# Attention kernel over 32 graphs: the turned LayerNorm 2 tile evacuated by VectorE, gelu as a step of each batch, new order tables

**Profile.** One profiled execution on the slowest core, in us unless ns is written; L12 is line 12 of the kernel. 1 busy time (PEld: TensorE's weight loads), 2 busy tenths in 40 slices (PEclk: granted clock), 3 DMA queues, 4 the chain that ended last, 5 costly groups with the idle time before them and its releaser, 6 DMA issues.

```text
span 647.5 us, 13998 instructions; the slowest of 8 cores (640.0 to 647.5 us)
## 1 busy us (share of the span) xinstructions
PE 572.3 (88%) x4438; PEld 454.9 (70%) x4438; DVE 402.6 (62%) x1662; ACT 453.2 (70%) x1211; POOL 230.0 (36%) x451
## 2 busy tenths in 40 slices
PE   5999899899999999999999999999763976899994
PEld 4899797677777777777777777777552434777993
DVE  4512644777777887877877877857544445834335
ACT  1443477888899898998998998998633924446552
POOL 1311543446445436436446446435431004110001
PEclk9999999999999999999999999999987896988877
DMA  7940000001001101101101101000000000000001
GB/s 194 328 134 2 0 3 2 19 16 34 21 16 33 29 7 34 35 3 33 34 1 34 35 1 34 2 2 3 2 1 0 0 1 0 2 0 2 0 1 32
DMA packets 14007, 18.27 MB, mean 28 GB/s; under 512 B 880, under 2 KB 10864, under 8 KB 13296
## 3 DMA queue, kind: packets, MB, share of 16 engines
q1 hardware_dynamic: 13936, 17.40, 9.4%
HBM read 16.87 MB, written 0.52 MB: 27 GB/s over the span
## 4 chain that ended last, share of the span: by engine, by line
PE 33%; ACT 25%; issue 9%; DVE 9%; POOL 2%; DVEq 0%; ACTq 0%; POOLq 0%
ACT Ex L633 14%; PE bank L1079 7%; PE bank L998 5%; PE bank L899 4%; PE bank L863 4%; ACT L670 3%; ACT hT L670 3%; ACT L673 3%; PE bank L982 2%; PE bank L885 2%; PE bank L886 2%; PE bank L908 1%; PE bank L940 1%; DVE bn L1231 1%; PE bank L938 1%
## 5 line engine op out<-in xcount | busy, mean ns | idle before, releaser
L1280 DVE CUSTOM_DVE_ANT_0 bank<-bank,MaskBias 128x256 f32<-128x256 f32 x256 | 101.3, 454 | 35.2 <-PE bank L899 35.2
L633 ACT ACTIVATE Ex<-bank,nmax 128x256 f32<-128x256 f32 x256 | 118.8, 482 | 4.3 <-DVE nmax L1280 4.3
L908 PE MATMUL bank<-ident,Ex 128*128 128x128 f32 x512 | 70.3, 276 | 12.7 <-ACT Ex L633 12.7
L494 POOL TENSOR_TENSOR rs<-ve,nhalf 128x2 f32<-128x2 f32 x104 | 74.2, 714 | 8.2
L908 PEld LDWEIGHTS bank<-ident,Ex 128*128 128x128 f32 x512 | 57.4, 141 | 20.9 <-ACT Ex L633 19.4
L646 ACT ACTIVATE PTs<-bank 128x512 f32<-128x512 f32 x128 | 66.5, 632 | 1.4 <-PE bank L803 1.4
L633 ACT ACTIVATION_READ_ACCUMULATOR Ex<-bank,nmax 128x1 f32 x256 | 55.3, 216 | 0.0
L493 POOL TENSOR_TENSOR ve<-mv,eps 128x2 f32<-128x2 f32 x104 | 20.6, 198 | 88.3 <-DVE mv L1234 87.3
L863 PE MATMUL bank<-AhT,Xn 128*128 128x256 f32 x128 | 36.8, 410 | 8.0 <-POOL Xn L542 8.0
L1079 PE MATMUL bank<-Hall,Wih 128*128 128x128 f32 (+3 forms) x144 | 40.1, 434 | 2.1 <-DVE Hall L1451 2.1
L504 POOL TENSOR_TENSOR rs<-ve,nhalf 128x2 f32<-128x2 f32 x32 | 22.2, 695 | 51.6 <-DVE ve L1256 51.6
(11 more groups left out here) (238 smaller groups left out, 1415.6 us busy)
## 6 DMA issues: line engine op xcount, KB each, us to landing
Tring<-in_xT SPq DMA_DIRECT2D x16, 256.0 KB, 3.1
Xring<-in_x SPq DMA_DIRECT2D x16, 256.0 KB, 4.3
Hall<-in_xT SPq DMA_DIRECT2D x1, 2048.0 KB, 18.5
weights<-in_weights SPq DMA_DIRECT2D x1, 1152.0 KB, 13.2
Hall<-in_xT SPq DMA_DIRECT2D x1, 1024.0 KB, 14.6
Wih<-in_L_gnn_WihT SPq DMA_DIRECT2D x1, 1024.0 KB, 20.6
Whh<-in_L_gnn_WhhT SPq DMA_DIRECT2D x1, 1024.0 KB, 23.9
Hall<-in_xT SPq DMA_DIRECT2D x1, 768.0 KB, 11.3
```

The costliest lines, as they stand in the source:

```text
L494: return g.tensor_tensor(out_, tmp, nhalf[:, 0:n_], ALU.pow)
L633: e = a.activation(Ex[h][:, j, :], Hd[h][:, j * N:(j + 1) * N], ACT.Exp, scale=-1.0, bias=nmax[:, h, j:j + 1], accum_out=rsum[par][:, h, j ...
L908: mm = pt.transpose(Hd[h][:, k * N + j * P:k * N + (j + 1) * P], Ex[h][:, j, k * P:(k + 1) * P], ident[:])
L1280: e = d.tensor_tensor_reduce(o, o, MaskBias[:, j, :], -1.0, LARGEST, ALU.add, ALU.min, nmax[:, h, j:j + 1])
```

**Old kernel.**

| what | us |
|---|---|
| time, median of 3 runs | 646.59 |
| the profiled execution's own time | 649.52 |
| its span on the slowest core (cores 640.0 to 647.5) | 647.5 |
| PE busy (TensorE matmul) | 572.3 (88%) |
| ACT busy (ScalarE) | 453.2 (70%) |
| DVE busy (VectorE) | 402.6 (62%) |
| POOL busy (GpSimd) | 230.0 (36%) |

**Task.**

```python
h  = relu(layernorm((L_norm @ x) @ Wc + bc, g1, be1));  x1 = h + x
q, k, v = heads(x1 @ Wq), heads(x1 @ Wk), heads(x1 @ Wv)          # 4 heads of 32
attn = softmax(where(adjacency > 0, q @ k.T / sqrt(32), -1e9))
o  = (attn @ v) @ Wo + bo
x2 = layernorm(x1 + o, g2, be2)
m  = gelu(x2 @ W1 + b1) @ W2 + b2
x  = layernorm(x + layernorm(x2 + m, g3, be3))
# layer L1: A_hat @ x, then @ W1.T, a batch norm over all 32 graphs, relu, @ W2.T, batch norm ...
```

**Patch.** The tile x2T (the normalised x2, turned, times g2 plus be2) is written out of its PSUM bank by VectorE (step e2, tensor_scalar with a multiply and an add) and no longer by ScalarE (step x2t, an activation). The gelu of a pair of batches, one ScalarE step that waited for both, becomes one step for each batch; the table loads for Gelu and Exp are called for only where the ScalarE order passes between gelu and the softmax steps. hT gets four tiles and x2T eight. All order tables are new (those of POOL and of the late start work are left out below).

```diff
@@ -72,28 +72,29 @@
 ORDER_A = {
-    "PE": [("P0", -5), ("w2", -8), ("w2", -7), ("P2", -5), ("qk", -3), ("l1", -10), ("S", -4), ("x2t", -6),
-        ("PV", -5), ("agg", -8), ("P2", -4), ("P1", -4), ("v", -3), ("l1", -9), ("x1t", -2), ("P0", -4),
-        ("P3", -4), ("wo", -5), ("qk", -2), ("S", -3), ("agg", -7), ("w1", -6), ("x2t", -5), ("PV", -4),
-        ("v", -2), ("w1", -5), ("x1t", -1), ("wo", -4), ("P1", -3), ("P3", -3)],
-    "ACT": [("P1", -4), ("qk", -2), ("l1", -9), ("agg", -7), ("S1", -3), ("x2t", -5), ("S3", -3), ("S0", -3),
-        ("R", -4), ("v", -2), ("gelu", -6), ("x1t", -1), ("S2", -3), ("P1", -3), ("P3", -3), ("P0", -3),
-        ("P2", -3), ("qk", -1), ("l1", -8), ("x2t", -4), ("S2", -2), ("S1", -2), ("agg", -6), ("R", -3),
-        ("S0", -2), ("v", -1), ("S3", -2), ("x1t", 0), ("P0", -2), ("P2", -2), ("P3", -2)],
-    "DVE": [("u4", -9), ("st4", -9), ("rec", -6), ("oT", -7), ("u1", -2), ("st1", -2), ("st2", -7), ("S1", -5),
-        ("n2", -7), ("S3", -5), ("S0", -5), ("z1", -2), ("u1", -1), ("bnH", -16), ("st1", -1), ("oT", -6),
-        ("S2", -5), ("bnH", -15), ("st2", -6), ("z1", -1), ("n2", -6), ("st3", -8), ("t4", -8), ("rec", -5),
-        ("u4", -8), ("st4", -8), ("st3", -7), ("S2", -4), ("S1", -4), ("S0", -4), ("t4", -7), ("S3", -4)],
...
+    "PE": [("l1", -9), ("v", -3), ("P2", -4), ("P0", -4), ("x1t", -2), ("P1", -4), ("wo", -5), ("P3", -4),
+        ("qk", -2), ("S", -3), ("agg", -7), ("PV", -4), ("x2t", -5), ("w1", -6), ("v", -2), ("w1", -5),
+        ("wo", -4), ("x1t", -1), ("w2", -6), ("P1", -3), ("P3", -3), ("w2", -5), ("P0", -3), ("l1", -8),
+        ("P2", -3), ("qk", -1), ("S", -2), ("x2t", -4), ("PV", -3), ("agg", -6)],
+    "ACT": [("S1", -4), ("R", -5), ("S2", -4), ("agg", -8), ("S0", -4), ("v", -3), ("S3", -4), ("x1t", -2),
+        ("P0", -4), ("P1", -4), ("P2", -4), ("P3", -4), ("l1", -9), ("qk", -2), ("S1", -3), ("agg", -7),
+        ("S3", -3), ("R", -4), ("gelu", -6), ("v", -2), ("gelu", -5), ("x1t", -1), ("S0", -3), ("S2", -3),
+        ("P1", -3), ("P3", -3), ("P0", -3), ("P2", -3), ("qk", -1), ("l1", -8)],
+    "DVE": [("rec", -6), ("bnH", -12), ("z1", -3), ("st2", -7), ("u1", -1), ("n2", -7), ("S1", -5), ("S3", -5),
+        ("st1", -1), ("z1", -2), ("e2", -7), ("bnH", -11), ("oT", -6), ("S2", -5), ("S0", -5), ("st2", -6),
+        ("u1", 0), ("st3", -8), ("t4", -8), ("n2", -6), ("u4", -8), ("st3", -7), ("st4", -8), ("t4", -7),
+        ("rec", -5), ("u4", -7), ("S1", -4), ("e2", -6), ("S2", -4), ("S0", -4), ("st4", -7), ("S3", -4),
+        ("oT", -5), ("st1", 0)],
...
@@ -227,7 +228,7 @@
         rs = [sb(f"rs{k}", [P, J]) for k in range(NLN)]
         bnE, mvE, veE, rsE = ([sb(f"{n}{s}", [P, SB * J] + k) for s in range(STREAMS)] for n, k in
                               [("bnE", [6]), ("mvE", [2]), ("veE", []), ("rsE", [])])
-        scratch = sb("scratch", [P, 1])
+        scratch = sb("scratch", [P, 2 * B])
         bnH = sb("bnH", [P, HC, B // 2, 6])
         mvH, veH, rsH, scH, shH = (sb(n, [P, HC, k]) for n, k in
                                    [("mvH", 2), ("veH", 1), ("rsH", 1), ("scH", 1), ("shH", 1)])
@@ -283,8 +284,8 @@
         Rs = sb("Rs", [P, N], scope=sa)
         oT = sb("oT", [P, N], scope=sa)
         n2 = [tiles(f"n2_{i}") for i in range(2)]
-        x2T = [sb(f"x2T{i}", [P, N], scope=sa) for i in range(KEPT)]
-        hT = [sb(f"hT{i}", [P, HC, N], scope=sa) for i in range(2)]
+        x2T = [sb(f"x2T{i}", [P, N], scope=sa) for i in range(2 * KEPT)]
+        hT = [sb(f"hT{i}", [P, HC, N], scope=sa) for i in range(KEPT)]
         n3, xb3 = tiles("n3"), tiles("xb3")
         Xn = [tiles(f"Xn{i}") for i in range(2)]
         aggT = [sb(f"aggT{i}", [P, N], scope=sa) for i in range(2)]
@@ -339,10 +340,10 @@
         xin_in = [sem(f"xin_in{i}") for i in range(RING)]
         pe = sems("pe", ["x1t", "qk", "v", "PV", "wo", "x2t", "w1", "w2", "agg", "l1", "S"])
         pe_P = [sem(f"pe_P{h}") for h in range(HEADS)]
-        act = sems("act", ["x1t", "qk", "v", "R", "x2t", "gelu", "agg", "l1"])
+        act = sems("act", ["x1t", "qk", "v", "R", "gelu", "agg", "l1"])
         act_exp = [sem(f"act_exp{h}") for h in range(HEADS)]
         act_PT = [sem(f"act_PT{h}") for h in range(HEADS)]
-        dve = sems("dve", ["st1", "z1", "rinv", "oT", "st2", "n2", "st3", "t4", "u4", "st4", "bnH"])
+        dve = sems("dve", ["e2", "st1", "z1", "rinv", "oT", "st2", "n2", "st3", "t4", "u4", "st4", "bnH"])
         dve_max = [sem(f"dve_max{h}") for h in range(HEADS)]
         pool = sems("pool", ["rs1", "x1", "rs2", "rs3", "xb3", "xn", "rs4", "save"])
@@ -411,7 +412,7 @@
             return Ob if k < EARLY else Wb[0]
-        HB_FREED = {"x1t": act["x1t"], "qk": act["qk"], "v": act["v"], "x2t": act["x2t"], "agg": act["agg"]}
+        HB_FREED = {"x1t": act["x1t"], "qk": act["qk"], "v": act["v"], "x2t": dve["e2"], "agg": act["agg"]}
         WB_FREED = {"w1": act["gelu"], "w2": dve["t4"], "l1": act["l1"]}
         block = ctx.enter_context(nc.Block())
@@ -604,6 +605,10 @@
                 evacuate_pre(y, u)
             a.wait_ge(s_const, 16 * NLOADS)
+            tabled = [step for step in in_order("ACT") if step[0] in ("gelu", "S0", "S1", "S2", "S3")]
+            opens = {y for x, y in zip(tabled, tabled[1:]) if y[0] == "gelu" != x[0]}
+            closes = {x for x, y in zip(tabled, tabled[1:]) if x[0] == "gelu" != y[0]}
+
             def x1t(b, par):
                 a.wait_ge(pe["x1t"], b + 1)
@@ -653,24 +658,18 @@
                 wait(a, dve["oT"], b)
                 a.activation(Rs[:], Ob[:, N:2 * N], ACT.Copy).then_inc(act["R"], 1)
-            def x2t(b, par):
-
-                a.wait_ge(pe["x2t"], b + 1)
+            def gelu(b, par):
+
+
+                if ("gelu", b) in opens:
+                    a.activation(scratch[:, 2 * b:2 * b + 1], eps[:, 0:1], ACT.Gelu)
+                a.wait_ge(pe["w1"], b + 1)
                 wait(a, pe["w2"], b + 1 - KEPT)
-                a.activation(x2T[b % KEPT][:], Hb[:, 0:N], ACT.Identity, bias=shift2[:, 0:1],
-                             scale=col["L0_gnn_g2"][:, 0:1]).then_inc(act["x2t"], 1)
-
-            def gelu(b, par):
-
-
-                wait(a, pe["w2"], b - par)
-                for i in range(2):
-                    a.wait_ge(pe["w1"], b - par + i + 1)
-                    for c in range(HC):
-                        e = a.activation(hT[i][:, c, :], Wb[i][:, c * N:(c + 1) * N], ACT.Gelu, bias=b1g[:, c:c + 1])
-                    e.then_inc(act["gelu"], 1)
-                if b < B - 2:
-                    a.activation(scratch[:], eps[:, 0:1], ACT.Exp)
+                for c in range(HC):
+                    e = a.activation(hT[b % KEPT][:, c, :], Wb[par][:, c * N:(c + 1) * N], ACT.Gelu, bias=b1g[:, c:c + 1])
+                e.then_inc(act["gelu"], 1)
+                if ("gelu", b) in closes:
+                    a.activation(scratch[:, 2 * b + 1:2 * b + 2], eps[:, 0:1], ACT.Exp)
             def agg(b, par):
@@ -684,7 +683,7 @@
                 a.activation(Hall[:, :, b, :], Wb[par][:].rearrange("p (c n) -> p c n", c=HC), ACT.Copy)\
                  .then_inc(act["l1"], 1)
-            steps = {"x1t": x1t, "qk": qk, "v": v, "R": R, "x2t": x2t, "gelu": gelu, "agg": agg, "l1": l1}
+            steps = {"x1t": x1t, "qk": qk, "v": v, "R": R, "gelu": gelu, "agg": agg, "l1": l1}
             for h in range(HEADS):
                 steps[f"S{h}"] = S(h)
                 steps[f"P{h}"] = Pt(h)
@@ -949,13 +948,13 @@
             def w1(b, par):
-                pt.wait_ge(act["x2t"], b + 1)
+                pt.wait_ge(dve["e2"], b + 1)
                 if b < 2:
                     pt.wait_ge(pre["U"], B // 2)
                 wait_bank(wb_before[par], WB_FREED, "w1", b)
                 for c in range(HC):
-                    mm = pt.matmul(Wb[par][:, c * N:(c + 1) * N], W1[:, c * P:(c + 1) * P], x2T[b % KEPT][:],
+                    mm = pt.matmul(Wb[par][:, c * N:(c + 1) * N], W1[:, c * P:(c + 1) * P], x2T[b % (2 * KEPT)][:],
                                    start=True, stop=True)
                 mm.then_inc(pe["w1"], 1)
@@ -964,9 +963,9 @@
                 pt.wait_ge(act["gelu"], b + 1)
                 wait_bank(wb_before[par], WB_FREED, "w2", b)
                 for j in range(J):
-                    pt.transpose(Wb[par][:, j * P:(j + 1) * P], x2T[b % KEPT][:, j * P:(j + 1) * P], ident[:])
+                    pt.transpose(Wb[par][:, j * P:(j + 1) * P], x2T[b % (2 * KEPT)][:, j * P:(j + 1) * P], ident[:])
                     for c in range(HC):
-                        mm = pt.matmul(Wb[par][:, j * P:(j + 1) * P], hT[par][:, c, j * P:(j + 1) * P], W2[:, c, :],
+                        mm = pt.matmul(Wb[par][:, j * P:(j + 1) * P], hT[b % KEPT][:, c, j * P:(j + 1) * P], W2[:, c, :],
                                        start=False, stop=(c == HC - 1), skip_group_check=True)
                 mm.then_inc(pe["w2"], 1)
@@ -1299,6 +1298,13 @@
                 wait(d, pe["x2t"], b - 1)
```

(14 more changed lines are left out.)

**Effect.** The edit saved 2.4% of the run time.

The kernel after takes 631.42 us (median) against 646.44 us for the kernel before on the same chip: ratio 0.9762, 95% interval 0.9743 to 0.9782, so 15.0 us or 2.4% faster. The forecast was 640.6 us with a range of 632 to 650. One of the four executions of the kernel after took 690.6 us, with the four cores of one die at a granted clock of 0.82 to 0.83 where the others had 0.97, and all ratios here compare undisturbed executions with undisturbed ones.

The account below looks back on a forecast made before the run. The prediction took TensorE to bound the pipeline and summed 646.6 - 8 (waits for ScalarE) + 3 (new waits) - 1 (emptying pipeline) = 640.6 us, with 8 chances in 10 for 632 to 650 us.

Parts of the forecast that it names:

- TensorE bounds the pipeline and what can be won is its idle time: Pipeline over 32 batches: TensorE busy 47.56 of 50 us; its idle time, 0.57 us a batch or 18 us, can be won.
- the moved evacuation goes to VectorE without making it the bound: Pipeline: VectorE gets 0.42 us a batch, going from 80% to about 84% busy, and stays under TensorE.
- half of the waits for ScalarE go: Pipeline: about half of TensorE's 0.5 us a batch of waits for Ex and V goes, 8 us over 32 batches.
- 3 us for new waits: Pipeline: the new order brings waits of its own, for VectorE and for the shared bank, costing 3 us.
- 1.0 us a batch off ScalarE: Ahead of the Ex steps: ScalarE loses the x2T evacuation, 0.57 us, and the idle time before it, 0.45 us a batch.
- two loads a pair: ScalarE's table loads stay at two a pair, since only the v step stands between the two gelu steps.
- the emptying pipeline: Where the pipeline empties: a gelu not waiting for its pair's second batch, and l1 nearer to x1t, give 1 us.
- The rival: Pipeline: x2T queues late on VectorE, bank release late, TensorE waits 0.2 us a batch more than it gains; 653 us; slower: 0.24.

**Why the prediction was right in kind and too small.**

**The main cause.** The prediction had 6.0 us less, and 15.0 us were measured. The kernel is faster because TensorE's idle time in the pipeline fell from 1.2 to 0.3 us per pair of batches, and a pair from 24.0 to 23.2 us (10.3 us over 15 pairs on core 7, of which the first two gained nothing). The rest, about 5 us, is made where the pipeline empties. Both parts of the change have a share in it, as the start of the affine step behind the pipeline shows (median of the cores): 498.3 us before, 493.2 us with x2T moved alone and the old tables (pair 23.8 us, time 0.9956 of before), 490.6 us with all else new and x2T left on ScalarE (23.6 us, 0.9890), 482.9 us with both (23.2 us, 0.9762).

The move of x2T works through one stretch in which ScalarE has no gap, from the first Ex of the odd batch (the exponential of the scores) over the Gelu table, the gelus and the Exp table to the last PTs (the turned Ex), and behind which TensorE waits. One x2T less in it takes 0.44 us off the pair with the new tables. With the old ones it takes 0.36 us off this half of the pair, but the step on VectorE delays a masked score in the other half, which costs 0.16 us there. The new tables with x2T left on ScalarE take 0.39 us off the pair, 0.27 of it in the half without gelu, where TensorE before took 1.33 us for eight turnings of Ex whose last Ex came late, against 0.87 us for eight whose Ex were ready, and the new tables put another step between two groups of four. That this is the reason is read from the traces; no run changed this order alone.

**Right: TensorE bounds the pipeline and what can be won is its idle time.** The prediction had 18 us over 32 batches as the most. 0.9 of 1.2 us a pair went.

**Right: the moved evacuation goes to VectorE without making it the bound.** It rose from 39.99 to 42.08 us of 50. But the step took 0.54 us and not 0.42 us, which the prediction took from oT, an evacuation with a second tensor as operand.

**Wrong in size: "half of the waits for ScalarE go", 8 us, less 3 us for new waits.** All of the waits for Ex and V went: 12.2 us in 280, which hold 11.7 pairs, or 1.05 us a pair and 16 us over 15.5 pairs. The new ones are 3.2 us in 280, 0.26 us a pair or 4 us in all. Net that is 12 us, of which 10.3 were measured over 15 pairs, as the first two gained nothing. So the freed waits should have been taken whole, 16 us and not 8. The size of the new ones came out near by luck: they were foreseen for VectorE and for the shared bank, and 2.9 of the 3.2 us are for ScalarE's PTs, 0.3 for the bank, none for VectorE. The reason given was wrong too: 1.0 us a batch off ScalarE does not act as load. With the new tables the x2T of the even batch is worth nothing (the half of the pair without gelu takes 9.24 us with x2T on either engine), and only the 0.45 us of the odd batch lies in the stretch.

**Left out: the place of the Gelu load.** The prediction counted two loads a pair before and after and stopped there. The number is the same, but the gain hangs on the place: with gelu unsplit and the load called for ahead of V the kernel took 0.9768 of before, as the changed one (0.9762), and with the load behind V, all else equal, 0.9950. There the load starts only when TensorE has made v (ScalarE waits 0.76 us for it), and the stretch is longer by 0.86 us. So the early load is what lets the new tables gain, and not a gain over the kernel before, where ScalarE went from V to the load with no such wait. That the gelu is a step of each batch, to which the prediction gave a part of 1 us in the emptying pipeline, carries nothing: with gelu unsplit and the early load the emptying takes 53.3 us, as in the changed kernel. The larger rings (four hT tiles and eight x2T tiles) were in every kernel with the new tables and were not tried alone. The Trainium skill, page "ScalarE: Activation LUTs", section "What ACT_TABLE_LOAD costs", has a load of about 1283 ns, with which the traces agree (1.28 us), and a drain of about 1380 ns with each switch, 2.66 us together. Here nothing of such a drain shows: in the kernel before the load follows V 0.03 us after its end and the gelu starts 0.01 us behind the load, and the measurement decides.

**Wrong in size: the emptying pipeline, 1 us foreseen, about 5.4 us measured** (58.7 to 53.3 us from the last QK to the affine step, medians of the cores). Three things are seen in the traces. The first is what TensorE waits for there, before (439 to 498 us) and, behind the dots, after (431 to 486 us):

```profile
PE bank L863 <- POOL Xn L542: 8.0, 4, 3.0
PE bank L967 <- ACT hT L670: 1.1, 1, 1.1
PE bank L958 <- ACT x2T L660: 0.7, 1, 0.7
...
PE bank L862 <- POOL Xn L543: 4.1, 1, 4.1
```

The waits for GpSimd's Xn, the normalised output of L0, go with the tables: they are 4.1 us with the new tables and x2T on ScalarE too, and 6.1 us with x2T moved alone. The wait for hT goes with the move: it is 0 with x2T moved alone, and 1.8 us with the new tables and x2T on ScalarE. The second is the Gelu load. Before, x2T of the last batch stood in ScalarE's queue ahead of the load, so the load came when x2T was done; after, it is over 2.3 us before w1 is:

```profile
472.60 0.56 ACT L660 ACTIVATE x2T<-bank,shift,cols 128x256 f32<-128x256 f32 x1 [0.98 <-PE bank L855]
473.19 1.28 ACT L670 ACT_TABLE_LOAD   x1
474.48 1.57 ACT L670 ACTIVATE hT<-bank,b1g 128x256 f32<-128x256 f32 x4
```

```profile
460.26 1.28 ACT L665 ACT_TABLE_LOAD   x1
461.56 0.20 ACT L665 ACTIVATE scratch<-eps 128x1 f32<-128x1 f32 x1
464.06 0.84 ACT L669 ACTIVATE hT<-bank,b1g 128x256 f32<-128x256 f32 x2 [2.30 <-PE bank L957]
```

With x2T alone moved to VectorE and the old tables this load is hidden as well. From the last QK to the affine step that kernel takes 56.7 us, the one with the new tables and x2T on ScalarE 54.6 us (medians), so of the 5.4 us the move alone gives 2.0, the tables alone 4.1, and the move on top of the tables 1.3. The last two Xn stand 2.3 us apart (472.43 and 474.69 us) where it was 5.0 us; with the GpSimd step rs3 moved alone it fell to 3.2 us and the kernel was no faster (1.0076). The third is the granted clock of TensorE, 0.88 to 0.95 by core in this stretch before (438 to 498 us) and 0.90 to 0.96 after (429 to 482 us). Before, the core with 0.95 took 56.5 us and the others 58.3 to 60.3, so up to about 2 us of the 5.4 can be clock. How the rest splits within the tables stays open.

**The rival** (x2T late on VectorE, the bank released late, 653 us) did not come: TensorE has no wait for x2T from 150 to 430 us. Of the 18 steps on VectorE in 200 us, nine wait for TensorE (4.1 us in all), and the other nine stand between masked scores without a gap. A bank released late is real elsewhere: in the old tables with aggT put behind the first Ex and qk a step earlier, TensorE waited 5.4 us in 280 for that bank and 8.8 us for GpSimd's x1T, and the kernel took 1.0135 of before. Two local repairs of the old tables therefore do not give what the new tables give.

**What to carry to other kernels.**

Where several engines share the bound, find the stretch in which one works without a gap and behind which the bounding engine waits; here an instruction taken out of it was worth its whole 0.44 us, and the same one in a wait nothing. Call for an activation table ahead of the wait for the data, by a small activation of its own, and keep steps that release a shared bank ahead of the loads. Before moving a step into a gap, look at when its input and the bank behind it are ready: a gap of 0.8 us was filled here with a step whose input came 0.7 us late.

**What the runs showed of the hardware.**

A per-partition multiply and add from a PSUM bank (128x256, two columns as operands) took 0.54 us on VectorE, an evacuation with a second tensor of the same size 0.41 us, and the ScalarE form of the former 0.57 us. So the move gained nothing by speed, only by place.

The part behind the pipeline, in which the code is the same, took 142 to 145 us or 148 to 150 us, core by core, as the granted clock went. With x2T back on ScalarE all eight cores of the profiled execution had the long form: some 80 us behind the start of the affine step the granted clock was 0.81, and it was 0.81 in every single microsecond from 560 to 595 us, a steady level; the kernel after had 1.00 in the same part of the code. Windows of that run, then of the kernel after:

```profile
572.00:592.00 20.00, 19.48 (x64) 13.47 (x63) 6.32 (x13) 14.26 (x28) 0.00 (x0) 0.81 0.00 1
```

```profile
562.00:582.00 20.00, 19.00 (x75) 13.55 (x74) 6.75 (x14) 14.04 (x29) 0.00 (x0) 1.00 0.00 1
```

The run with the load ahead of V had both forms side by side (core 0 627.0 us at a mean clock of 0.969, core 5 631.9 us at 0.950, with the affine step at 483.0 and 483.6 us). A ratio between two of these kernels can thus hold 4 to 5 us that the edit did not make. The pair times don't, at a granted clock of 1.00 in the pipeline, and the start of the affine step holds only what the clock does where the pipeline empties, some 2 us.
